# A decoder layer on one core: the cross readout moved to the head of each step of TensorE's loop

**Profile.** How to read it: one execution, slowest core, us unless ns; L and a number is a source line. 1 busy time by engine, 2 the same in 40 slices (tenths; PEclk the granted TensorE clock), 3 DMA queues, 4 the chain that set the end, 5 groups by cost and what they waited for, 6 DMA issues and landing times. The chain is left out here.

```text
span 221.8 us, 10836 instructions
## 1 busy us (share of the span) xinstructions
PE 193.1 (87%) x4064; PEld 150.5 (68%) x4064; DVE 173.6 (78%) x555; ACT 150.5 (68%) x422; POOL 135.8 (61%) x290
## 2 busy tenths in 40 slices
PE   4989998999899889999999999989999879666653
PEld 4777777868586668777878787868787655333331
DVE  1235489888985979988979998989889898987750
ACT  3469655867684876979686869687968555765411
POOL 6400326477828483768594857685766798797830
PEclk9999999999999999999999999999999996958555
DMA  5999000100011101010101010101010110000011
GB/s 175 396 332 298 6 3 3 50 21 33 27 28 40 35 30 47 25 47 25 49 25 47 24 47 16 58 14 58 24 50 24 47 51 24 3 1 27 1 46 47
DMA packets 11474, 12.79 MB, mean 58 GB/s; under 512 B 1009, under 2 KB 10801, under 8 KB 11442
## 3 DMA queue, kind: packets, MB, share of 16 engines
q1 hardware_dynamic: 11442, 12.41, 17.4%
HBM read 10.31 MB, written 2.10 MB: 56 GB/s over the span
## 5 line engine op out<-in xcount | busy, mean ns | idle before, releaser
L2012 POOL TENSOR_TENSOR zh<-hh,gd 128x352 f32<-128x352 f32 x32 | 30.3, 954 | 7.1 <-DVE hh L1317 6.4
L331 PE MATMUL ps<-yaT,wqk 128*128 128x128 f32 x256 | 31.5, 276 | 1.4 <-ACT yaT L664 1.3
L331 PEld LDWEIGHTS ps<-yaT,wqk 128*128 128x128 f32 x256 | 29.8, 192 | 2.1 <-ACT yaT L664 1.8
L315 PE MATMUL ps<-wg,zT 128*128 128x352 bf16 x128 | 25.4, 342 | 0.9 <-ACT zT L664 0.6
L1182 DVE TENSOR_REDUCE mx<-ps 128x16 f32<-128x1024 f32 x16 | 19.5, 1219 | 7.1 <-PE ps L367 7.1
L769 ACT ACTIVATE th_sb<-ps,th 128x352 f32<-128x352 f32 x32 | 17.3, 552 | 9.5 <-PE ps L315 4.8
L1928 POOL TENSOR_TENSOR rs<-ve,neghalf 128x1 f32<-128x1 f32 x32 | 20.3, 635 | 2.7
L664 ACT ACTIVATE hT<-ps 128x256 bf16<-128x256 bf16 (+1 forms) x32 | 15.2, 490 | 8.2 <-PE ps L309 8.1
L721 ACT ACTIVATE pT<-ps 128x512 f32<-128x512 f32 x32 | 18.1, 597 | 2.2 <-PE ps L404 1.6
L505 PE MATMUL ps<-wd,hT 128*128 128x256 bf16 x96 | 16.3, 317 | 3.6 <-ACT hT L664 2.8
L2034 POOL TENSOR_SCALAR hq<-zh,qh 128x704 f32<-128x704 f32 x16 | 13.6, 848 | 9.3 <-DVE qh L1346 9.0
(11 more groups left out here) (121 smaller groups left out, 516.0 us busy)
## 6 DMA issues: line engine op xcount, KB each, us to landing
ct_in<-ctx_t SPq DMA_DIRECT2D x16, 128.0 KB, 2.1
cn_in<-ctx_n SPq DMA_DIRECT2D x16, 128.0 KB, 2.2
out<-o_out SPq DMA_DIRECT2D x16, 128.0 KB, 1.7
wg<-gate_t SPq DMA_DIRECT2D x1, 1408.0 KB, 7.4
x_in<-x SPq DMA_DIRECT2D x1, 1024.0 KB, 10.9
wd<-down_t SPq DMA_DIRECT2D x1, 640.0 KB, 8.6
wqk<-wqkv_t SPq DMA_DIRECT2D x1, 512.0 KB, 4.3
x_in<-x SPq DMA_DIRECT2D x1, 512.0 KB, 9.6
```

Of the source, the lines that this page charges most:

```text
L315: last = pe.matmul(bank[:, :], zT[:, t % 2, c, :], wg[:, c, first:first + HALF], start=(c == 0), stop=(c == DC - 1))
L331: last = pe.matmul(qk_ps[:, e * P:(e + 1) * P], wqk[:, c, e * P:(e + 1) * P], yaT[:, t % 2, c, :], start=(c == 0), stop=(c == DC - 1))
L2012: G.tensor_tensor(zh[:, t % 2, part], hh[:, t % 2, part], gd[:, part], ALU.mult).then_inc(ev[f"zh_d{j}"], 1)
```

**Old kernel.**

| | before |
|---|---|
| time, median of 3 runs (us) | 222.06 (221.17 to 223.62) |
| the profiled execution: time, span (us) | 223.61, 221.8 |
| PE busy | 193.1 (87%) |
| PEld (weight loads) busy | 150.5 (68%) |
| DVE busy | 173.6 (78%) |
| ACT busy | 150.5 (68%) |
| POOL busy | 135.8 (61%) |
| PE busy in each 10 us from 85 to 175 us | 9.74, 9.76, 9.80, 10.00, 9.50, 9.81, 9.42, 10.00, 9.60 |
| DVE busy in the same stretches | 9.19, 8.61, 9.12, 8.90, 8.55, 9.40, 8.71, 8.73, 8.96 |

**Computes.**

```python
x = x + attn(layernorm(x))              # 16 heads of 16, causal softmax, W_qkv, W_out
x = x + cross(layernorm(x), ctx, mask)  # one head over 256 channels, keys = values = ctx
x = x + ffn(x)                          # bit_linear: rms norm, activations rounded to 8 bits,
                                        # weights to -1, 0, 1; 256 -> 2*704, silu gate, 704 -> 256
def cross(h, ctx, mask):
    s = einsum('bsd,bmd->bsm', h, ctx) / sqrt(256)
    a = softmax(where(mask, s, -1e30))
    return einsum('bsm,bmd->bsd', a, ctx)   # the cross readout (zero where a row's mask is empty)
```

**Modification.** In `step`, the cross readout moves from third place, behind the self-attention readout and the transpose of ya, to first. As the loop runs steps one after another, it now stands directly behind the transpose of z of the step before. Nothing else changes: neither the other engines' queues, nor the prologue, nor the epilogue.

```diff
             def step(s):
+                cross_readout(s - 3, ("pxT_d", s - 2))
                 readout(s - 1, ("q_d", s + 1), ("k0_d", s + 1), ("k1_d", s + 1))
                 transpose_ya(s + 1, ("zT_d", s - 3))
-                cross_readout(s - 3, ("pxT_d", s - 2))
                 gate_up_1(s - 4, ("mx_d", s + 1))
                 gate_up_0(s - 4, ("mx_d", s + 1))
```

**Estimate beforehand.** TensorE was taken as the loop's bound, busy 9.4 to 10.0 us of every 10; gains of 0.6 to 0.9 us and losses of 0.9 to 1.4 us net about 0.4 us slower: 222.5 us, range 220.6 to 224.9.

**Effect.** New time over old: 1.0092, so slower.

| | after |
|---|---|
| time, median of 6 runs (us) | 224.62 (224.28 to 225.85); before, in the same comparison, 222.72 |
| ratio, 95% interval | 1.0092 (1.0050 to 1.0134) |
| the profiled execution: time, span (us) | 224.43, 222.6 |
| PE, PEld busy | 192.9 (87%), 149.4 (67%) |
| DVE, ACT, POOL busy | 173.3 (78%), 150.4 (68%), 135.3 (61%) |

A forecast was written before the change was run, and what follows sets the result against it.

The forecast's parts named there:

- Direction and range: Whole kernel: net about 0.4 us slower, 222.5 us, range 220.6 to 224.9 us; chance of within 1%: 0.78.
- The sum: Over the loop's ten steps: gains of 0.6 to 0.9 us against losses of 0.9 to 1.4 us, net about 0.4 us slower.
- The early cross readout wins almost nothing: VectorE waits only 0.3 us in all for the cross readout, so an earlier result wins almost nothing there.
- The gain from hidden waits: Step heads: 0.44 us more work in front hides the transpose of ya's wait for bank 0, 0.5 us in two steps.
- The wait for late cross weights: Step heads: the cross readout stands 0.2 to 0.4 us where its weights land late, in three of nine steps.
- The later copy of ya: ScalarE copies ya before normalising x1, so the transpose of yx slips: two steps, 0.2 to 0.4 us each.
- VectorE's waits mostly absorb the later readout: VectorE gets the self-attention readout later (TensorE runs it 0.44 us later), mostly absorbed by its waits for TensorE.

**Why the prediction was right, and which of its terms were off.**

The main cause of the measured outcome: the queues of ScalarE and VectorE are written for the old order of TensorE's, and with the cross readout at the head of each step ScalarE comes late in five of the loop's ten steps and VectorE in one, so that TensorE waits. The median grew from 222.72 to 224.62 us. In the profiles the loop, from the transpose of z ahead of its first step (step 5) to the one that ends its last (step 14), grew from 114.52 to 116.44 us. With four instructions of ScalarE's queue moved to fit, the loop of the changed kernel takes 115.18 us; with a fifth, and three small ones of VectorE, 114.83 us and the kernel 222.59 us, a ratio of 0.9987 (0.9959 to 1.0015) to the kernel before. The first four of these moves in the kernel before change nothing (114.56 us).

- **Direction and range** held: slightly slower, within 1%. But the net was put at 0.4 us and is 1.9 us. The measured 224.62 us lie 0.3 us below the top of the range (224.9 us), and the interval of the ratio reaches 1.3%: the width of the range saved the forecast, and that part is luck.
- **The sum** did not follow from its own terms. Two late transposes of yx and three late cross readouts, at 0.2 to 0.4 us each, make losses of 1.0 to 2.0 us, where 0.9 to 1.4 us were written; and of the gains of 0.6 to 0.9 us only one term was priced, 0.5 us. Measured between marks in each step, the gains are 0.3 us and the four losses told below 2.1 us; the other 0.2 us are spread over the steps at less than 0.1 us each.
- **"The early cross readout wins almost nothing"** held. VectorE waited 0.3 us in all for it before, and had the readout's sums ahead of the residual in its queue. That wait is gone, and no step got shorter through it.
- **The gain from hidden waits was too large.** The transpose of ya waited 0.5 us in two steps until ScalarE had emptied bank 0, and more work in front was to hide that. The head of a step, from the transpose of z to the first gate matmul, got shorter by 0.25 us in one of the two (step 8), and by 0.07 us in step 12. In the other (step 6) nothing could be won, as TensorE waits further on in that step for yx, 1.03 us before and 0.56 us after; steps 5 and 6 together took 25.51 us in both kernels. And the three pieces are not worth the same in another order: from the start of the first of them to the gate matmuls they took 1.39 to 1.41 us before and 1.55 to 1.57 us after where no data was late. The cross readout starts 0.44 us ahead of the gate matmuls in the old order, but 0.60 us ahead of the readout in the new one. The readout checks five semaphores before its first matmul; that these checks take the difference is not shown. Most of it is won back between the transpose of z and the first piece, so the head of an undisturbed step (10 and 14) is only 0.05 us longer.
- **The wait for late cross weights** was foreseen, with 0.2 to 0.4 us in three steps. Steps 7 and 13 lost 0.32 and 0.50 us by it, of an idle time of 0.90 us each: ScalarE copied the cross weights behind zT, the transposed z, and that copy itself waited for TensorE, so the head of the step began with two copies in a row. Moving the two copies of weights ahead of zT alone took 0.40 and 0.41 us off these steps. In steps 5 and 6 such waits (0.25 and 0.16 us) cost nothing, as the later wait for yx had room for them.
- **The later copy of ya** was foreseen for two steps with 0.2 to 0.4 us each; from the gate matmuls to the transpose of yx both (8 and 11) lost 0.43 and 0.42 us. As the head of step 8 was shorter, that step as a whole lost 0.14 us, and step 11 lost 0.45 us. With the cross readout between the readout and the transpose of ya, where it never waits but ya is as late, these losses stayed (the loop 115.62 us). With yx normalised ahead of the next ya, step 11 was back at 11.44 us (11.45 us before the change), and step 8 at 11.28 us (11.24 us).
- **A third way for it to bite was missed**: the copy of v stands behind that of ya in step 10, and the transpose of yx writes the bank that v is copied from, so it started when that copy was done, 0.21 us later than before. With v copied first the step took 10.73 instead of 10.96 us. The Trainium skill says in "PSUM — Partial Sum Buffer", section "PSUM bank collisions raise a hardware error", that accesses to PSUM are to be guarded by bank (or bank and quadrant), not by address. Here both buffers lie in bank 1, and the trace shows what the guard costs when one user of a shared bank moves.
- **"VectorE's waits mostly absorb the later readout"** held with one exception. VectorE waited 1.8 us for the readout instead of 0.2 us, but only in step 9 did the delay get through, to the rounded hidden activations of the feed-forward and to their transpose (0.2 us). Three small instructions moved into that wait ended it.

What these losses share is one property of the two engines, as the trace shows them: whoever stands behind a late instruction is late too, ready or not. The cross weights of step 13 could have been copied in the 0.86 us in which ScalarE waited for the transpose of z; with their copy put ahead of zT's, they were there 0.2 us before that transpose began. The Trainium skill states the rule in "TensorE: Matmul & The Clock Gate", section "Architectural detail: the array is 16× 32×32, not 1× 128×128": the queues of ScalarE and VectorE are strict first in, first out. The trace agrees.

**What to carry to other kernels.**

An order of instructions is tuned across engines: before moving one on the fullest engine, look up, for each piece that is moved or pushed back, what its consumer's queue does behind it, and which data its own start now needs earlier. Sum the pushed-back pieces with their consumers step by step, with the buffers that they share. Here the moved instruction gained nothing and waited for its own data (0.82 us in two steps); the transpose of ya, which it pushed back by up to 0.48 us, was the cause of as much (0.87 us in three steps), through the copies behind it. When a reordering loses, moving the few instructions that now wait, and trying the same moves on the old order as a control, tells how much of the loss is the order itself: here 0.3 us of the loop's 1.9 us were left. Only the first four moves were tried on the old order, so for the last 0.35 us that control is missing.

**What had not been expected of the hardware.**

The profiled execution of the kernel before (223.61 us) shows only 0.8 us less than that after (224.43 us), though its loop is 1.92 us shorter. From the last transpose of z of the loop to the end it took 50.95 us, the one after 49.35 us, with the same instructions. The difference goes with TensorE's granted clock, which moves between 2.4 and 1.2 GHz (1.00 and 0.50 in the last column but two) while the epilogue's chain leaves TensorE idle for up to 1.48 us at a time. The same six matmuls of a down projection, behind the same wait of 1.27 us, took 1.44 us before and 0.82 us after. Two stretches, before and then after; they lie at the same times and so do not hold quite the same work (stretch, its length, busy us of PE, PEld, DVE, ACT, POOL, granted clock, DMA share, GB/s):

```profile
185.00:190.00 5.00, 5.00 (x35) 3.14 (x33) 4.08 (x13) 3.25 (x10) 4.17 (x10) 0.77 0.00 0
210.00:215.00 5.00, 3.64 (x18) 2.05 (x18) 2.44 (x6) 0.98 (x2) 2.74 (x6) 0.50 0.16 52
```

```profile
185.00:190.00 5.00, 3.85 (x30) 2.42 (x31) 4.80 (x17) 2.96 (x8) 4.26 (x10) 1.00 0.08 27
210.00:215.00 5.00, 2.97 (x21) 1.90 (x20) 3.16 (x8) 2.05 (x6) 4.41 (x9) 0.68 0.16 52
```

This need not be the change's doing. All seven profiled kernels have the same epilogue on TensorE: the two with a mean clock of 0.938 (the kernel before, and the one with the cross readout between the readout and the transpose of ya) took 51.0 us for it, the five with 0.951 to 0.956, the old order with four moves on ScalarE among them, 49.3 to 49.5 us. And of the kernel before alone, executions with a mean clock of 0.937 to 0.939 took 223.5 to 224.0 us, those with 0.962 or 0.963 took 221.5 to 221.9 us. So two profiles of a kernel that ends with little work for TensorE can differ by 1.6 us for this reason; the length of the loop, where the clock is 1.00 throughout, compares better than the spans.
